# A layer norm that also writes the RMS-normed tile, turned and evicted by query tile

## What was changed

VectorE writes two tiles from one mean and variance: the layer-normed `x2` and the RMS-normed `qrot`. GpSimd makes both factors in one power, of v + 1e-5 and of v (1 + 1e-6) + 1e-11. The four gates stand between the norm tiles. The normed tile is turned and evicted by query tile in two banks, and its turns stand between the key projections; the keys use other banks. The first context projection of the next row stands ahead of the turns, and the load of the fourth weight chunk is issued behind the context load.

```diff
+KBANKS = (2, 3, 5, 6)
...
# SyncE
                     if ahead:
                         wait(y_fin, NC)
                         sp.dma_start(cT, a["cT"][r1].rearrange("(k p) t -> p k t", p=P)).then_inc(cT_in, 16)
+                    wait(y1_ps, NT)
+                    chunk(4, qw[:, :, 0:512])
...
-                    wait1(y1_ps, NT)
-                    chunk(4, qw[:, :, 0:512])
...
# TensorE
-                wait(hn_ok, NT)
-                for k in range(ND):
-                    for t in range(NT):
-                        last = turn(ps[:, k, t * P:(t + 1) * P], qrot[:, t, k * P:(k + 1) * P])
+                def turn_hidden(t):
+                    wait(hn_ok, t + 1)
+                    if t >= 2:
+                        wait(hT_out, t - 1)
+                    for k in range(ND):
+                        last = turn(ps[:, t % 2, k * P:(k + 1) * P], qrot[:, t, k * P:(k + 1) * P])
                     hT_ps.by(last)
-                wait(hT_out, ND)
...
+                if ahead:
+                    come_in(0)
+                turn_hidden(0)
+                turn_hidden(1)
                 filled(r, 2)
                 for t in range(NT):
-                    project(2, (4, 5, 6, 3)[t], t, k2_ps)
-                    if ahead:
-                        come_in(t)
+                    wait(hT_out, t + 1)
+                    project(2, KBANKS[t], t, k2_ps)
+                    if t + 2 < NT:
+                        turn_hidden(t + 2)
+                    if ahead and t + 1 < NC:
+                        come_in(t + 1)
                 filled(r, 3)
                 for t in range(NT):
+                    if t == 2:
+                        wait(k2_rot, 1)
...
# ScalarE
-                for t in range(NT):
-                    wait(x2_ok, t + 1)
-                    hsq.by(go(qrot[:, t, :], x2[:, t, :], ACT.Square, accum_out=ssq[:, t, 0:1]))
-                for t in range(NT):
-                    wait(hrms, t + 1)
-                    hn_ok.by(go(qrot[:, t, :], x2[:, t, :], ACT.Copy, scale=rms[:, t, 0:1]))
-                for k in range(ND):
-                    wait(hT_ps, k + 1)
-                    hT_out.by(go(hT[:, k, :], ps[:, k, :], ACT.Copy, scale=anw[:, k:k + 1]))
+                def hidden_out(t):
+                    wait(hT_ps, t + 1)
+                    for k in range(ND):
+                        ins = go(hT[:, k, t * P:(t + 1) * P], ps[:, t % 2, k * P:(k + 1) * P], ACT.Copy, scale=anw[:, k:k + 1])
+                    hT_out.by(ins)
+
+                if ahead:
+                    pad(0)
+                hidden_out(0)
+                hidden_out(1)
                 for t in range(NT):
                     wait(k2_ps, t + 1)
                     if t >= 2:
                         wait(ksum, t - 1)
-                    ksq.by(go(sqj[:, t % 2, :], ps[:, (4, 5, 6, 3)[t], :], ACT.Square))
-                    if ahead:
-                        pad(t)
+                    ksq.by(go(sqj[:, t % 2, :], ps[:, KBANKS[t], :], ACT.Square))
+                    if t + 2 < NT:
+                        hidden_out(t + 2)
+                    if ahead and t + 1 < NC:
+                        pad(t + 1)
...
# VectorE, first attention
-                layer_norm(wait1, step, lambda t: x1[:, t, :], lambda t: ps[:, 4 + t % 2, :],
-                           y1_ps, mv1, rstd1, x1_ok, lambda t: x1[:, t, :])
-                for c in range(NC):
+
+                def gate(c):
                     wait1(zsilu, c + 1)
                     wait1(y_fin, NC)
                     yg_ok.by(tt(uc[:, c, :], uc[:, c, :], qrot[:, c, :], ALU.mult))
...
+                for t in range(NT):
+                    wait1(y1_ps, t + 1)
+                    step(tt(x1[:, t, :], x1[:, t, :], ps[:, 4 + t % 2, :], ALU.add))
+                    step(nc.vector.bn_stats(stat[:, t, :], x1[:, t, :]))
+                    v.sem_inc(met, 1)
+                    mv1.by(nc.vector.bn_aggr(mv[:, t, :], stat[:, t, :]))
+                    if t:
+                        normed(t - 1)
+                    if t >= 2:
+                        gate(t - 2)
+                normed(NT - 1)
+                gate(NC - 2)
+                gate(NC - 1)
                 v.wait_ge(stored, r * 48 + 1)
-                layer_norm(wait1, step, lambda t: x2[:, t, :], lambda t: ps[:, BANKS[t], :],
-                           ygT_ps, mv2, rstd2, x2_ok, lambda t: x1[:, t, :])
+
+                def hidden(t):
+
+                    wait1(rstd2, t + 1)
+                    hn_ok.by(ts(qrot[:, t, :], x2[:, t, :], mv[:, t, 0:1], rs2[:, t, 1:2], ALU.subtract, ALU.mult))
+                    ts(x2[:, t, :], x2[:, t, :], mv[:, t, 0:1], rs2[:, t, 0:1], ALU.subtract, ALU.mult)
...
# GpSimd
-                    root(wait1, gs1, mv[:, t, 1:2], rstd[:, t:t + 1], 1.0, LN_EPS, rstd2)
+                    pool.sem_inc(met, 1)
+                    gs1.by(ts(rs2[:, t, 0:1], mv[:, t, 1:2], 1.0, LN_EPS, ALU.mult, ALU.add))
+                    gs1.by(ts(rs2[:, t, 1:2], mv[:, t, 1:2], 1.0 + RMS_EPS, RMS_EPS * LN_EPS, ALU.mult, ALU.add))
+                    wait1(gs1, gs1.n)
+                    rstd2.by(tt(rs2[:, t, :], rs2[:, t, :], minus_half[:, 0:2], ALU.pow))
...
-                for t in range(NT):
-                    wait(hsq, t + 1)
-                    rms_root(ssq[:, t, 0:1], rms[:, t, 0:1], D, hrms)
```

More of the change, by code:

```diff
@@ L185, in build @@
         stat, mv, rstd = rb("stat", [P, NT, 6]), rb("mv", [P, NT, 2]), rb("rstd", [P, NT])
+        rs2 = rb("rs2", [P, NT, 2])
         r1, r2 = rb("r1", [P, NT]), rb("r2", [P, NT])
@@ L229, in build @@
         vs1, vsm, vs2 = signal("v_step1", V_STEPS1), signal("v_stepm", V_STEPSM), signal("v_step2", V_STEPS2)
-        gs1, gsm, gs2 = signal("g_step1", 2 * NT), signal("g_stepm", NC * CHAIN), signal("g_step2", 3 * NT + KV * NT)
+        gs1, gsm, gs2 = signal("g_step1", 3 * NT), signal("g_stepm", NC * CHAIN), signal("g_step2", 2 * NT + KV * NT)
         q1_ps, k1_ps, v1_ps = signal("q1_ps", HB), signal("k1_ps", 1), signal("v1_ps", 1)
@@ L240, in build @@
         mv1, x1_ok, rstd1 = signal("mv1", NT), signal("x1_ok", NT), signal("rstd1", NT)
-        yg_ok, mv2, x2_ok, rstd2 = signal("yg_ok", NC), signal("mv2", NT), signal("x2_ok", NT), signal("rstd2", NT)
+        yg_ok, mv2, hn_ok, rstd2 = signal("yg_ok", NC), signal("mv2", NT), signal("hn_ok", NT), signal("rstd2", NT)
         xin_ps, xdbl_ps, dtp_ps = signal("xin_ps", NC), signal("xdbl_ps", 1), signal("dtp_ps", NC)
@@ L250, in build @@
         dug_ok, hc_ok = signal("dug_ok", NC), signal("hc_ok", STEPS)
-        hT_ps, k2_ps, v2_ps, k2T_ps = signal("hT_ps", ND), signal("k2_ps", NT), signal("v2_ps", NT), signal("k2T_ps", KV)
+        hT_ps, k2_ps, v2_ps, k2T_ps = signal("hT_ps", NT), signal("k2_ps", NT), signal("v2_ps", NT), signal("k2T_ps", KV)
         q2_ps, q2T_ps = signal("q2_ps", KV * NT), signal("q2T_ps", H2)
@@ L256, in build @@
         op_ps, tokT_ps, lg_ps = signal("op_ps", KV * NT), signal("tokT_ps", ND), signal("lg_ps", 1)
-        hsq, hn_ok, hT_out, v2_out = signal("hsq", NT), signal("hn_ok", NT), signal("hT_out", ND), signal("v2_out", NT)
+        hT_out, v2_out = signal("hT_out", NT), signal("v2_out", NT)
         ksq, k2T_out, qsq, q2T_out = signal("ksq", NT), signal("k2T_out", KV), signal("qsq", KV * NT), signal("q2T_out", H2)
@@ L263, in build @@
         oadd, hid_ok, lsub, route_ok = signal("oadd", KV * NT), signal("hid_ok", 1), signal("lsub", 1), signal("route_ok", 1)
-        hrms, krms, qrms, orms = signal("hrms", NT), signal("krms", NT), signal("qrms", KV * NT), signal("orms", NT)
+        krms, qrms, orms = signal("krms", NT), signal("qrms", KV * NT), signal("orms", NT)
         def restart():
@@ L1170, in first_attention, with normed @@
                     yg_ok.by(tt(uc[:, c, :], uc[:, c, :], qrot[:, c, :], ALU.mult))
-                v.wait_ge(stored, r * 48 + 1)
-                layer_norm(wait1, step, lambda t: x2[:, t, :], lambda t: ps[:, BANKS[t], :],
-                           ygT_ps, mv2, rstd2, x2_ok, lambda t: x1[:, t, :])
+                def normed(t):
+                    wait1(rstd1, t + 1)
+                    x1_ok.by(ts(x1[:, t, :], x1[:, t, :], mv[:, t, 0:1], rstd[:, t:t + 1], ALU.subtract, ALU.mult))
+                for t in range(NT):
[11 more added lines that the diff above has]
+                gate(NC - 1)
+                v.wait_ge(stored, r * 48 + 1)
+                def hidden(t):
+                    wait1(rstd2, t + 1)
+                    hn_ok.by(ts(qrot[:, t, :], x2[:, t, :], mv[:, t, 0:1], rs2[:, t, 1:2], ALU.subtract, ALU.mult))
+                    ts(x2[:, t, :], x2[:, t, :], mv[:, t, 0:1], rs2[:, t, 0:1], ALU.subtract, ALU.mult)
+                for t in range(NT):
+                    wait1(ygT_ps, t + 1)
+                    step(tt(x2[:, t, :], x1[:, t, :], ps[:, BANKS[t], :], ALU.add))
+                    step(nc.vector.bn_stats(stat[:, t, :], x2[:, t, :]))
+                    v.sem_inc(met, 1)
```

(8 more changed lines are left out.)

## What the kernel has to compute

```python
x = _layernorm(x + attn(x), axis=-1)                     # first attention
x = _layernorm(x + mixer(ctx_1024, x), axis=-1)          # state-space mixer: y * silu(x) at its end
x = _layernorm(x + ffn(x), axis=-1)

def _layernorm(x, axis=-1, eps=1e-05):
    m = jnp.mean(x, axis=axis, keepdims=True)
    v = jnp.var(x, axis=axis, keepdims=True)
    return (x - m) / jnp.sqrt(v + eps)

# at the head of ffn (hidden is the layer-normed x):
def rmsnorm(x, w, eps=1e-06):
    xf = x.astype(jnp.float32)
    n = jax.lax.rsqrt(jnp.mean(xf * xf, axis=-1, keepdims=True) + eps)
    return (xf * n).astype(x.dtype) * w

h = rmsnorm(hidden, attn_norm_w)
q = (h @ q_w.T).reshape(B, S, Hq, hd)
k = (h @ k_w.T).reshape(B, S, Hkv, hd)
v = (h @ v_w.T).reshape(B, S, Hkv, hd)
```

## Baseline

| what | value |
|---|---|
| median of three runs | 2860.41 us |
| the profiled execution's own time | 2863.85 us |
| its span | 2862.0 us |
| TensorE busy | 2257.9 us (79%) |
| VectorE busy | 1578.4 us (55%) |
| ScalarE busy | 971.9 us (34%) |
| GpSimd busy | 932.4 us (33%) |
| mean granted TensorE clock | 0.894 of full speed |

### One profiled run, no edit

How to read it: one execution, slowest core, us unless ns; L and a number is a source line. 1 busy time by engine, 2 the same in 40 slices (tenths; PEclk the granted TensorE clock), 3 DMA queues, 4 the chain that set the end, 5 groups by cost and what they waited for, 6 DMA issues and landing times. The chain is left out here.

```text
span 2862.0 us, 31871 instructions
## 1 busy us (share of the span) xinstructions
PE 2257.9 (79%) x8079; PEld 1171.6 (41%) x8080; DVE 1578.4 (55%) x2471; ACT 971.9 (34%) x2343; POOL 932.4 (33%) x870
## 2 busy tenths in 40 slices
PE   2576769889998779899969889898789944888880
PEld 1222234444443344444434444454345532444540
DVE  3388855777667467774855677657444420111116
ACT  1244324333454343333723333455233311222220
POOL 0377622546512145544221546512210013000007
PEclk8776779999989899998979999989899966999995
DMA  7233412233332113333211233332101036411117
GB/s 268 82 120 128 150 44 68 81 111 133 131 113 73 48 60 118 104 125 141 101 34 68 74 118 104 129 130 75 44 30 44 1 143 228 159 52 51 59 52 231
DMA packets 109569, 287.75 MB, mean 101 GB/s; under 512 B 14017, under 2 KB 15553, under 8 KB 107217
## 3 DMA queue, kind: packets, MB, share of 16 engines
q1 hardware_dynamic: 104272, 269.00, 27.3%
q0 software_dynamic: 5120, 16.78, 1.8%
HBM read 242.86 MB, written 42.88 MB: 100 GB/s over the span
## 5 line engine op out<-in xcount | busy, mean ns | idle before, releaser
L1402 POOL TENSOR_TENSOR hc<-st,bcr 128x512 f32<-128x512 f32 x256 | 353.9, 1383 | 675.2 <-DVE st L1102 538.0
L492 PE MATMUL ps<-hc,ident 128*128 128x512 f32 x512 | 314.7, 710 | 99.3 <-POOL hc L1402 71.8
L1102 DVE TENSOR_TENSOR_SCAN st<-dA,dBu 128x512 f32<-128x512 f32 x256 | 372.9, 1457 | 30.3 <-issue 0.5
L454 PE MATMUL ps<-wring,xT 128*128 128x512 f32 x768 | 348.4, 604 | 3.3 <-ACT xT L905 3.3
L454 PE MATMUL ps<-wring,attnT 128*128 128x512 f32 x640 | 280.5, 594 | 10.0 <-DVE attnT L1141 6.3
L1097 DVE TENSOR_TENSOR dBu<-du,bcr 128x512 f32<-128x512 f32 x256 | 212.2, 829 | 63.9 <-POOL du L1389 39.2
L820 ACT ACTIVATE dA<-dtv,a_neg 128x512 f32<-128x512 f32 x256 | 182.6, 721 | 161.4 <-POOL du L1389 98.2
L449 PE MATMUL ps<-ident,prob 128*128 128x128 f32 x1280 | 204.0, 289 | 34.6 <-ACT turned L971 29.9
L1755 DVE TENSOR_TENSOR hmid<-gact,ps 128x352 f32<-128x352 f32 x39 | 20.3, 521 | 379.1 <-ACT gact L1683 320.1
L454 PEld LDWEIGHTS ps<-wring,xT 128*128 128x128 f32 x768 | 146.2, 194 | 188.1 <-issue 186.9
L449 PEld LDWEIGHTS ps<-ident,prob 128*128 128x128 f32 x1280 | 160.1, 149 | 121.9 <-issue 70.2
(11 more groups left out here) (187 smaller groups left out, 3439.0 us busy)
## 6 DMA issues: line engine op xcount, KB each, us to landing
bcr<-bc_scratch SPq DMA_DIRECT2D x256, 512.0 KB, 3.7
wring<-in_qw SPq DMA_DIRECT2D x16, 1024.0 KB, 5.1
wring<-in_ow SPq DMA_DIRECT2D x16, 1024.0 KB, 6.2
wgu<-in_wgu SPq DMA_DIRECT2D x8, 1408.0 KB, 6.9
slot_scratch<-x SPq DMA_DIRECT2D x1, 9984.0 KB, 32.6
xin<-slot_scratch SPq DMA_DIRECT2D x39, 256.0 KB, 2.6
y_scratch<-yo SPq DMA_DIRECT2D x39, 256.0 KB, 2.0
wring<-in_kvw SPq DMA_DIRECT2D x8, 1024.0 KB, 8.6
```

What stands on the lines that cost most here:

```text
L454: last = mm(dst, lhs(k), rhs(k), start=(k == 0), stop=(k == n - 1))
L492: ya_ps.by(mm(ps[:, 7, :], ident[:], hc[:, i % RING, :], start=(n == 0), stop=(n == NS - 1)))
L1102: scan_ok.by(nc.vector.tensor_tensor_scan(st[:, i % RING, :], dA[:, i % AHEAD, :], dBu[:, i % 2, :], 0.0, ALU.mult, ALU.add))
L1402: hc_ok.by(tt(hc[:, i % RING, :], st[:, i % RING, :], bcr[:, i % RING, 1, :], ALU.mult))
```

## A guess before measuring

TensorE, nearly idle between the first attention's output projection and the second's key projection in each batch row, was taken as all on the path; 3 x 10.2 + 10.5, about 41 us, off 2860.4 gives 2819 us, range 2803 to 2838.

## On the chip

Run time went down by 1.5%.

The changed kernel takes 2814.53 us, the median of four runs (2810.16 to 2814.95), against 2857.24 us for the kernel before in its four (2853.45 to 2861.75). The ratio is 0.9846, 95% interval 0.9826 to 0.9867: 42.7 us faster. The profiled execution has a span of 2812.6 us.

A forecast was written before the change was run, and what follows sets the result against it.

The forecast's parts named there:

- The start of the key products: First batch row, second attention: key products start near 403.8 instead of 415.2 us, 11.4 us earlier, after tile 1's quarter turn.
- The jump and the context projection: Context projection ahead of the first turn, around the loop's jump: takes 1 to 1.5 us off the gain in three rows.
- the 10.2 that were forecast for each of these rows: Net gain taken for each of three batch rows in the sum, 3 x 10.2 + 10.5 us.
- The gates: Between norm tiles, one gate is left behind the last SiLU: 395.1 instead of 396.2 us, 1.05 us less.
- Two turns for one context projection cancel: Key stage: two quarter turns (1.8 us) move in, one context projection leaves; cancels in the first three rows, not the last.
- The clock: Last row: slow products (28.5 us for 61) may give some back, against the two turns that nothing cancels there; no size given.
- The fear that a denser stream would be granted less clock: Evictions and shared banks hold TensorE, less clock, over 11 us a row given back: about 2872 us; chance of slower 0.03.
- The sum: Four batch rows together: 3 x 10.2 + 10.5, about 41 us off 2860.4 us, giving 2819 us.

## Afterwards

### Why the prediction was right, and where its steps were off

**The main cause.** The kernel is 42.7 us faster (2857.24 to 2814.53 us) because the key products of each batch row no longer wait for the RMS norm, the turns (transposes on TensorE) and the evictions (ScalarE's copies from PSUM to SBUF) of all four query tiles. They start 8.6 us (rows 0 and 3) or 12.1 us (rows 1 and 2) behind the first turn of the gated tiles, against 19 and 21.3 us before: 39.1 us in the four rows. In rows 0 and 3 the last tile's norm ends under the first products; in rows 1 and 2 the last tile is nearly written when they start (its write begins at 929.53 us and the first product at 930.01, in row 1), and what no longer stands ahead is the Squares, second roots and Copies, and the turns and evictions of tiles 2 and 3.

The gain takes both parts. With the fused norm but turns and evictions behind the last tile the kernel took 2840.8 us (18.4 us off); with turns by tile but ScalarE's Squares and Copies for all four tiles ahead of the evictions, 2851.2 us (8.0 us off). Neither reaches half, and their sum, 26.4 us, leaves 16 us that only the two together bring. (The 16 us are rough. Each of the three differences is known to within some 5 us; both kernels keep the gates between the norm tiles, 2.5 us that the sum counts twice; and the second had a handicap of its own, ScalarE's eviction of a context projection ahead of the Squares. By the starts of the key products alone each part brings 14 us in the four rows and both 39, which leaves 11.)

A tile that is out early is of full use only if it is turned early, and the other way round. What the fusion gives is chiefly that early tile. With no fusion at all, but Square, root, Copy and eviction ordered by tile, the kernel took 2832.9 us (26.1 us off) and its products started 11.1 us behind the gated tiles' first turn; the work taken off ScalarE and GpSimd is the last 2.5 us of that start. That kernel is 16.3 us slower than the one with the fused norm that it was made from; 9.1 us of this lie in the stages of the change. Its first attentions, the same code, ran at a lower clock and took 7.6 us more in sum, and why is open.

**The start of the key products: right in size.** The forecast had VectorE's second write (0.52 us a tile) delay tile 1 while the gates pull it forward, and the products 11.4 us earlier in the first row, less 1 to 1.5 us for a context projection put ahead around the loop's jump. Measured from the output projection's start they are 11.0 us earlier in row 0 and in row 3, 9.9 and 9.7 in rows 1 and 2. The RMS-normed tile 1 is out at 404.35 us and the products start 1.03 us behind it, where the forecast had 0.92 us for the turn alone, a quarter of sixteen turns that had taken 3.67 us. That these agree is luck: the turn takes 0.66 us, and the product then waits 0.31 us for ScalarE's eviction of tile 0, which the sum did not name.

**The jump and the context projection: near in size, wrong in where.** For the first context projection ahead of the turns, around the loop's jump, 1 to 1.5 us were taken off in each of three rows. In row 0, where there is no jump, it cost under 0.1 us: the products start 8.59 us behind the gated tiles' first turn, and 8.52 with it put back. In rows 1 and 2 the products start 3.5 us later than in row 0, behind 2.8 us in which TensorE waited at the jump for nothing that the profile names. But the kernel before paid 2.4 us there as well, on GpSimd, so the gain is 9.3 and 9.1 us in these rows, and 9.9 and 9.7 with the gates, within 0.5 of the 10.2 that were forecast for each of these rows. With the context projection back behind the first key projection the kernel took 2816.6 us, no different: in rows 1 and 2 the products start 3.3 to 3.5 us earlier and run slower at first. The Trainium skill ("Runtime: NRT & Kernel Launch", Instruction fetch mechanics) says that a taken branch to code outside the fetched pages stalls until it has been loaded. The traces agree with it in so far as the wait stands at the loop's jump in rows 1 and 2 (2.83 and 2.90 us) and not where the first row enters the loop; no run here shows the fetch itself.

**The gates: mis-sized.** Two of the four gates now stand between norm tiles and two behind the last, of which one runs under the last SiLU, so one is left behind it, as forecast; 1.05 us a row was to come of it. It is 0.6 to 0.7. The power of the last root now takes 0.88 us beside a gate, where it took 0.55 us before, and the last tile of the norm waits for it: 0.3 us are given back. The Trainium skill ("SBUF — State Buffer", SBUF: two separate sides) says that a VectorE instruction with two inputs in SBUF keeps a reading GpSimd instruction from the port that they share. The trace agrees in so far as the power outlasts the gate: the gate ends at 394.36 us, and the power, at 393.89 under way for the profile, ends 0.41 us behind it.

**Two turns for one context projection cancel: wrong by 0.8 us a row, in favour.** The two quarter turns were taken at 1.8 us from a row at the low clock; in the running stream each takes 0.44 us (408.91 to 409.35 us), and the context projection that leaves 1.7. From the first key product to the end of the values row 0 takes 33.6 us, against 34.4.

**The clock: wrong in where.** Some speed was expected back in the last row, none in the others. In rows 1 and 2 the first eight key products took 5.9 us before and take 3.7 now, at a granted clock of 1.00 of 2.4 GHz from their first one, since the context projection ahead ran in their place at the lower level of 1.2 GHz (0.54 granted over 924.66 to 928.00 us); that is 2.2 us a row. With the context projection put back they took 4.5 and 4.8 us, so about half of the 2.2 us comes without it ahead. In the last row nothing is put ahead, they take 6.1 us, and that stage is 1.2 us longer than before. The fear that a denser stream would be granted less clock and cost over 11 us a row did not come true: from the first key product to the end of the values rows 0 to 2 were granted 1.00.

**The sum: partly luck.** By rows the trace has 47 us off, 41.6 by the earlier starts and 5.6 behind them, of which the forecast of 41 has the first and nothing of the second. It lay near the 42.7 us of the medians because some 4 us of the 47 do not show there; lengths in untouched stages drift by a few us, and where these 4 went is open.

### What to carry to other kernels

Before a chain of small steps over several tiles, ask when the first tile is out and who can use it: fusing two norms and turning by tile brought 18 and 8 us apart and 43 together, and reordering the whole old chain by tile, with no fusion, brought 26. Measure a change in such a chain from one event of the stage to the next in the trace; the whole moves by several us with the clock of stages that nobody touched. And where a loop's jump lies in a gap, an engine may pay it on the path, here GpSimd before and TensorE after: look in the rows of the loop's second and third turn, not in the first.

### What the runs showed of the hardware that was not expected

- The first attention, the same instructions in all kernels and rows, took from 138.0 to 143.5 us with granted clocks of 0.93 to 0.89. It was 139.59 us three times over in one kernel and 142.0 us twice in another, so part of it repeats; but the changed kernel's own three took 138.0, 141.9 and 139.5 us. What decides at which point the clock falls was not tried.
- An engine's jump back in the loop shows as 2.4 us (GpSimd) and 2.5 to 2.9 us (TensorE) of waiting for nothing that the profile names. Such waits stand on GpSimd in other places too (2.1 us in the last batch row's second attention), so it is the place, in rows 1 and 2 and not in row 0, that tells it.
- A power on GpSimd, 128x1, mostly takes 0.55 us, and 0.88 us when a VectorE multiply of two SBUF tiles has begun before it; beside an add that reads PSUM or beside statistics it stays at 0.55 us.
- Turning by tile with the norm not fused kept only 8.0 us, where its own stages account for 14; the rest of that difference stays open.
